# Row numbers of routed tiles: by one-hot products on chip, and a new order of the tail

**Trace summary.** The page is one execution under the profiler, slowest core; times in us unless marked ns, Lnnn a source line. Parts: engine busy times, 40 slices in busy tenths (PEclk is TensorE's granted clock), DMA queues, the critical chain, the costliest instruction groups (busy, mean ns, idle before and its releaser), DMA issues. The chain is left out here.

```text
span 758.0 us, 14532 instructions
## 1 busy us (share of the span) xinstructions
PE 631.4 (83%) x4778; PEld 428.1 (56%) x4778; DVE 522.8 (69%) x1246; ACT 479.3 (63%) x1460; POOL 269.7 (36%) x388
## 2 busy tenths in 40 slices
PE   6657787798787999968799966789976989999993
PEld 3324444464453466536445744554655479999992
DVE  2829999969699887869888977888762313434342
ACT  2558999898687779978777998687763311111110
POOL 0075451122586310436840100103002235666653
PEclk9877899999698999958989998999997899999997
DMA  4498057510012593000159670001000176877720
GB/s 144 113 353 242 22 120 116 114 24 0 1 29 50 127 180 70 2 0 1 29 119 163 98 242 1 1 29 36 1 29 1 54 268 220 303 264 247 253 71 0
DMA packets 54506, 78.42 MB, mean 103 GB/s; under 512 B 10231, under 2 KB 41725, under 8 KB 52608
## 3 DMA queue, kind: packets, MB, share of 16 engines
q1 hardware_dynamic: 45728, 64.50, 32.5%
q10 hardware_dynamic: 4880, 6.16, 2.7%
q0 software_dynamic: 3824, 6.83, 2.7%
HBM read 58.06 MB, written 22.15 MB: 106 GB/s over the span
## 5 line engine op out<-in xcount | busy, mean ns | idle before, releaser
L1218 ACT ACTIVATE w_exp<-banks_ps,mneg 128x256 f32<-128x256 f32 (+3 forms) x512 | 272.2, 566 | 29.8 <-DVE mneg L1438 27.4
L1438 DVE TENSOR_REDUCE mneg<-banks_ps 128x1 f32<-128x384 f32 (+3 forms) x352 | 213.4, 628 | 14.8 <-PE banks_ps L865 14.4
L863 PE MATMUL banks_ps<-w_exp 96*128 96x256 bf16 (+3 forms) x512 | 128.7, 320 | 60.0 <-ACT w_exp L1218 52.7
L863 PEld LDWEIGHTS banks_ps<-w_exp 96*128 96x128 bf16 x512 | 45.4, 102 | 134.9 <-ACT w_exp L1218 85.7
L1218 ACT ACTIVATION_READ_ACCUMULATOR w_exp<-banks_ps,mneg 128x1 f32 x512 | 121.3, 241 | 0.0
L1468 DVE SCALAR_TENSOR_TENSOR w_exp<-w_exp,ratio 128x128 f32<-128x128 f32 (+3 forms) x172 | 104.8, 635 | 2.1
L865 PE MATMUL banks_ps<-mask,identb 128*128 128x128 bf16 (+2 forms) x352 | 91.0, 258 | 0.0
L1078 PE MATMUL banks_ps<-tables,w_exp 128*128 128x128 f32 x736 | 85.9, 275 | 0.0
L1078 PEld LDWEIGHTS banks_ps<-tables,w_exp 128*128 128x128 f32 x736 | 84.1, 192 | 0.1
L884 PE MATMUL banks_ps<-ident,w_exp 128*128 128x128 f32 x429 | 73.1, 293 | 2.1 <-ACT logits L1179 1.1
L884 PEld LDWEIGHTS banks_ps<-ident,w_exp 128*128 128x128 f32 x429 | 53.2, 153 | 18.6 <-issue 9.6
(11 more groups left out here) (166 smaller groups left out, 1204.7 us busy)
## 6 DMA issues: line engine op xcount, KB each, us to landing
w_exp<-w_up_in SPq DMA_DIRECT2D x23, 1024.0 KB
w_exp<-q_parts SPq DMA_DIRECT2D x96, 128.0 KB, 7.3
slot_tokens<-x ACTq DMA_DIRECT2D x1, 4864.0 KB, 28.4
work<-x_in SPq DMA_DIRECT2D x8, 512.0 KB, 8.9
w_exp<-w_down_in SPq DMA_DIRECT2D x8, 512.0 KB, 8.7
q_parts<-w_exp SPq DMA_DIRECT2D x6, 512.0 KB
w_exp<-k_parts SPq DMA_DIRECT2D x18, 128.0 KB
gated_rows<-work SPq DMA_DIRECT2D x4, 512.0 KB, 6.8
```

What stands on the lines that cost most here:

```text
L863: nc.tensor.matmul(o[:, n], q_stack[0:KROWS, qt, (2 * g + s) * 4 + r + n, :], k_stack[0:KROWS, b % 2, 2 * g + s, 0:qt + 1, :], start=(n == ...
L1218: ins = nc.scalar.activation(probs[:, K % NPROB, s, n * w:(n + 1) * w], here[:, n * w:(n + 1) * w], ACT.Exp, bias=mneg[:, (2 * K + s) % 6, ...
L1438: nc.vector.tensor_reduce(out=mneg[:, (2 * K + s) % 6, 0:heads], in_=bank_of("bank", b, 2 * k + s)[:, 0:heads * w].rearrange("p (r k) -> p ...
```

**Old kernel.**

- time, three runs: 760.48, 762.28, 762.99 us
- span of the profiled execution: 758.0 us
- PE busy: 631.4 us, 83%
- DVE busy: 522.8 us, 69%
- ACT busy: 479.3 us, 63%
- POOL busy: 269.7 us, 36%

**Task.**

```python
# x (4, 512, 256); 16 heads in 4 groups, two softmax maps per head
diff = softmax(q1 k1^T) - lam * softmax(q2 k2^T)        # causal
out  = group_norm(diff @ v) @ Wo                        # mean/var per head over tokens and channels
x    = layernorm(x + out)
# feed-forward: top-1 of 8 experts per token, plus a shared network
gate   = sigmoid(max(x @ router.T))
routed = silu_mul((x * gate) @ w_gate_up[e]) @ w_down[e]   # e = argmax of the router
shared = silu_mul(x @ shared_gate_up) @ shared_down
x      = layernorm(x + routed + shared)
```

**Change tried.** The scatter of token numbers, its DRAM table, the fill of that table and the loads from it go. Instead each token's place is cut into a block of 32 and a position in it. VectorE makes, for each of 16 groups of 128 tokens, two 128x32 one-hot matrices of the position (one weighted by the token's line, one by the number of its group less a constant) and one 128x92 matrix that marks the block; TensorE sums their products, 32 in all, into a 32x92 result, and VectorE writes the row numbers from it with four operations. The last shared network uses the four score banks, not the three others. Task lists are kept per engine, with the tail's order of each its own. The ratio of two softmax sums is computed by two one-column operations where a group has one head.

```diff
-COPIES = 64
-FILLS = 19
+SUB = 32
+PARTS = P // SUB
+NSUB = NROUTE * PARTS
...
-SCORE_KINDS = ("bank", "start")
+SCORE_KINDS = ("bank", "start", "last_gate", "last_up", "last_down")
...
-            act.wait_ge(none_set, 1)
-            act.dma_start(slot_tokens.rearrange("(p n c) o -> p n (c o)", p=P, n=FILLS),
-                          none_yet.unsqueeze(1).to_broadcast([P, FILLS, E * COPIES])).then_inc(none_filled, 16)
...
-                elif name == "ids":
-                    t = b * QT + arg
...
-                    nc.gpsimd.indirect_dma_start(out=slot_tokens, out_offset=bass.IndirectOffsetOnAxis(ap=slot[:, t:t + 1], axis=0),
-                                                 in_=tokens_wide[:, arg], in_offset=None).then_inc(tokens_scattered, 16)
...
             sp.wait_ge(owners_done, 1)
             load_upper(0)
-            sp.wait_ge(tokens_scattered, NTOK * 16)
-            for i in range(2):
-                load_ids(i)
             load_upper(1)
             load_upper(2)
...
+                elif name == "rows":
+                    for first, end in ((0, NTOK - QT), (NTOK - QT, NTOK)):
+                        pe.wait_ge(lands_ready, 1 + first // (NTOK - QT))
+                        for t in range(first, end):
+                            for u in range(2):
+                                last = nc.tensor.matmul(here[0:SUB, 0:NSUB], onehot[:, t, u], lands[:, t], start=(t == 0 and u == 0), stop=(t == NTOK - 1 and u == 1))
...
+            def mark_columns(b):
+                for t in range(b * QT, (b + 1) * QT):
+                    nc.vector.tensor_scalar(onehot[:, t, 0], columns, rank_in[:, t:t + 1], float(t * P - NONE), ALU.is_equal, ALU.mult)
+                    nc.vector.tensor_scalar(onehot[:, t, 1], columns, rank_in[:, t:t + 1], lines[:], ALU.is_equal, ALU.mult)
...
+                if heads > 1:
+                    nc.vector.scalar_tensor_tensor(ratio[:, pair, :, 0:heads], ...)
+                else:
+                    for i in range(2):
+                        ins = nc.vector.tensor_scalar(ratio[:, pair, i, 0:1], total1[:, qt % 2, g + i, r:r + 1], neglam[:],
+                                                      inv2[:, pair, i, 0:1], ALU.mult, ALU.mult)
...
+                    for low, high in ((0, NTOK - QT), (NTOK - QT, NTOK)):
+                        if low > 0:
+                            mark_columns(b)
+                        both = [P, high - low, NSUB]
+                        nc.vector.tensor_tensor(lands[:, low:high], places.unsqueeze(1).to_broadcast(both),
+                                                lands_at[:, low:high].unsqueeze(2).to_broadcast(both), ALU.is_equal).then_inc(lands_ready, 1)
+                elif name == "onehot":
+                    mark_columns(arg)
+                elif name == "rows":
+                    dve.wait_ge(far_full, v)
+                    for n in range(PARTS):
+                        ins = nc.vector.tensor_scalar(rows_of[n * SUB:(n + 1) * SUB], here[0:SUB, n:NSUB:PARTS], float(NONE), None, ALU.add)
+                        ins.then_inc(rows_ready, 1)
...
+TAIL = {
+    "pe": [
...
+        ("logits", 2), ("retake", 3), ("logits", 3), ("last_gate", 0), ("rank", 0), ("last_up", 0), ("last_gate", 1), ("last_up", 1), ("rows", 0),
+        ("last_gate", 2), ("last_up", 2), ("last_gate", 3), ("last_up", 3), ("last_down", 0), ("last_down", 1), ("last_down", 2), ("last_down", 3),
+    ],
...
+    "dve": [
...
+        ("drain", 4), ("drain", 5), ("drain", 6), ("stat", 2), ("stat", 3), ("onehot", 0),
+        ("onehot", 1), ("onehot", 2), ("mean", 0), ("var", 0), ("project", 0), ("project", 1), ("project", 2), ("project", 3), ("top", 0),
+        ("choose", 0), ("gate", 0), ("rank", 0), ("rows", 0), ("last_hid", 0), ("last_hid", 1), ("last_hid", 2), ("last_hid", 3), ("last_down", 0),
```

More of the change, by code:

```diff
@@ L68, in link, with mark, after @@
     def link(self, ins):
+        self.after(self.mark(ins))
+    def mark(self, ins):
         self.n += 1
         ins.then_inc(self.sem, 1)
-        self.eng.wait_ge(self.sem, self.n)
+        return self.n
+    def after(self, n):
+        self.eng.wait_ge(self.sem, n)
 PER_BANK = [max(1, QT // (qt + 1)) for qt in range(QT)]
@@ L85 @@
 FIRST, MIDDLE, LAST = 0, 1, 2
[L86 to L156, removed]
@@ L168 @@
[L168 to L181, removed]
-HEAD = [("v", 0, 0)] + [("prep", _k, 0) for _k in range(5)]
[L185 to L199, removed]
@@ L200, with put @@
-MISC_TASKS = ("v", "denom", "mean", "var", "project", "retake", "logits", "rank", "shared_gate", "shared_up", "shared_down", "bias")
-def tasks_at(b, k, half=None):
+TASKS = {(kind, engine, k, half): [] for kind in range(3) for engine in ("pe", "act", "dve", "pool") for k in range(NG) for half in ("mid", "end")}
+def put(kind, engine, k, half, *tasks):
+    TASKS[kind, engine, k, half].extend(tasks)
+put(FIRST, "pe", 0, "end", ("prep", 5, 0))
+put(FIRST, "pe", 1, "end", ("prep", 6, 0))
+put(FIRST, "pe", 3, "end", ("prep", 7, 0))
@@ new lines @@
+put(FIRST, "pe", 7, "end", ("denom", 0, 0))
+put(FIRST, "pe", 16, "end", ("denom", 1, 0))
+put(FIRST, "pe", 21, "end", ("bias", 0, 0))
+put(FIRST, "pe", 30, "mid", ("denom", 2, 0))
+put(FIRST, "act", 0, "end", ("prep", 5, 0))
+put(FIRST, "act", 1, "end", ("prep", 6, 0))
+put(FIRST, "act", 3, "end", ("prep", 7, 0))
+put(FIRST, "act", 7, "end", ("denom", 0, 0))
+put(FIRST, "act", 16, "end", ("denom", 1, 0))
+put(FIRST, "act", 21, "end", ("bias", 0, 0))
+put(FIRST, "act", 30, "mid", ("denom", 2, 0))
@@ new lines @@
+put(FIRST, "dve", 20, "end", ("stat", 0, 0))
+put(FIRST, "dve", 21, "end", ("stat", 1, 0))
+put(FIRST, "pool", 37, "mid", ("residual", 0, 0))
+put(MIDDLE, "pe", 0, "end", ("v", 0, 0), ("prep", 0, 0))
+put(MIDDLE, "pe", 1, "end", ("prep", 1, 0))
+put(MIDDLE, "pe", 2, "end", ("prep", 2, 0))
+put(MIDDLE, "pe", 3, "end", ("prep", 3, 0))
+put(MIDDLE, "pe", 4, "end", ("denom", 3, 1), ("prep", 4, 0))
+put(MIDDLE, "pe", 5, "end", ("prep", 5, 0))
+put(MIDDLE, "pe", 6, "end", ("prep", 6, 0))
+put(MIDDLE, "pe", 7, "end", ("prep", 7, 0), ("denom", 0, 0))
@@ new lines @@
+put(MIDDLE, "pe", 9, "end", ("mean", 0, 1))
+put(MIDDLE, "pe", 11, "mid", ("var", 0, 1))
+put(MIDDLE, "pe", 12, "end", ("project", 0, 1))
+put(MIDDLE, "pe", 14, "end", ("project", 1, 1))
+put(MIDDLE, "pe", 15, "end", ("denom", 1, 0))
+put(MIDDLE, "pe", 16, "end", ("retake", 0, 1), ("project", 2, 1))
+put(MIDDLE, "pe", 17, "end", ("logits", 0, 1))
+put(MIDDLE, "pe", 18, "end", ("retake", 1, 1))
+put(MIDDLE, "pe", 19, "mid", ("logits", 1, 1), ("project", 3, 1))
+put(MIDDLE, "pe", 20, "end", ("retake", 2, 1))
@@ new lines @@
+put(MIDDLE, "pe", 21, "end", ("logits", 2, 1))
+put(MIDDLE, "pe", 23, "mid", ("retake", 3, 1))
+put(MIDDLE, "pe", 24, "end", ("logits", 3, 1))
+put(MIDDLE, "pe", 26, "end", ("shared_gate", 0, 1))
+put(MIDDLE, "pe", 27, "mid", ("rank", 0, 1))
+put(MIDDLE, "pe", 28, "end", ("shared_up", 0, 1))
+put(MIDDLE, "pe", 29, "end", ("shared_gate", 1, 1))
+put(MIDDLE, "pe", 30, "end", ("shared_up", 1, 1))
+put(MIDDLE, "pe", 31, "mid", ("denom", 2, 0))
+put(MIDDLE, "pe", 31, "end", ("shared_gate", 2, 1))
+put(MIDDLE, "pe", 32, "end", ("shared_up", 2, 1))
@@ new lines @@
+put(MIDDLE, "pe", 34, "mid", ("shared_gate", 3, 1))
+put(MIDDLE, "pe", 34, "end", ("shared_up", 3, 1))
+put(MIDDLE, "pe", 35, "end", ("shared_down", 0, 1))
+put(MIDDLE, "pe", 38, "end", ("shared_down", 1, 1))
+put(MIDDLE, "pe", 39, "end", ("shared_down", 2, 1))
+put(MIDDLE, "pe", 42, "mid", ("shared_down", 3, 1))
+put(MIDDLE, "act", 0, "end", ("v", 0, 0), ("prep", 0, 0))
+put(MIDDLE, "act", 1, "end", ("prep", 1, 0))
+put(MIDDLE, "act", 2, "end", ("prep", 2, 0))
+put(MIDDLE, "act", 3, "end", ("prep", 3, 0))
@@ new lines @@
+put(MIDDLE, "act", 4, "end", ("denom", 3, 1), ("prep", 4, 0))
+put(MIDDLE, "act", 5, "end", ("prep", 5, 0))
+put(MIDDLE, "act", 6, "end", ("prep", 6, 0))
+put(MIDDLE, "act", 7, "end", ("prep", 7, 0), ("denom", 0, 0))
+put(MIDDLE, "act", 10, "mid", ("centre", 0, 1), ("centre", 1, 1))
+put(MIDDLE, "act", 11, "end", ("scale", 0, 1), ("scale", 1, 1))
+put(MIDDLE, "act", 14, "end", ("x2", 0, 1))
+put(MIDDLE, "act", 15, "end", ("denom", 1, 0))
+put(MIDDLE, "act", 16, "end", ("retake", 0, 1), ("x2", 1, 1))
@@ new lines @@
+put(MIDDLE, "act", 17, "end", ("logits", 0, 1))
+put(MIDDLE, "act", 18, "end", ("x2", 2, 1), ("retake", 1, 1))
+put(MIDDLE, "act", 19, "mid", ("logits", 1, 1))
+put(MIDDLE, "act", 20, "end", ("retake", 2, 1))
+put(MIDDLE, "act", 21, "end", ("logits", 2, 1), ("x2", 3, 1))
+put(MIDDLE, "act", 23, "mid", ("retake", 3, 1))
+put(MIDDLE, "act", 24, "end", ("logits", 3, 1))
+put(MIDDLE, "act", 25, "end", ("top", 0, 1))
+put(MIDDLE, "act", 26, "end", ("shared_gate", 0, 1))
+put(MIDDLE, "act", 28, "mid", ("gate", 0, 1))
@@ new lines @@
+put(MIDDLE, "act", 29, "end", ("shared_gate", 1, 1))
+put(MIDDLE, "act", 31, "mid", ("denom", 2, 0))
+put(MIDDLE, "act", 31, "end", ("shared_gate", 2, 1))
+put(MIDDLE, "act", 34, "mid", ("shared_gate", 3, 1))
```

(214 more changed lines are left out.)

188 lines of the change are left out of this document (85 added, 103 removed).

**Outcome.** Change in run time: +1.1%.

The changed kernel took 770.51 us, the median of four runs (768.69 to 772.20), beside 762.17 us of the kernel before, now also the median of four (760.48 to 762.99): a ratio of 1.0111, 95% interval 1.0085 to 1.0137, so 8.3 us slower. The profiled executions span 769.1 and 758.0 us; the latter lies at the low end of what its kernel takes, so differences between those two traces come out some 2 to 3 us larger than between the medians.

A forecast was written before the change was run, and what follows sets the result against it. TensorE was taken to bound the kernel where the change acts last; 762.3 us plus 2.3 for the tail, less 2.0 for the fill and 1.0 for the rest of attention, gave 761.6 us, range 756.0 to 766.5.

The forecast's parts named there:

- the split ratio costs two 0.07-spaced operations for one: nothing: Attention loop: computing the ratio with two operations spaced 0.07 us apart in place of one adds no time.
- 32 columns I take as 0.09: Tail, between channel statistics and head mean: 24 VectorE marks take 2.2 us, less 0.5 idle, so 1.7 us more.
- end of the row-number loads: Tail, before the first routed tile: removing the loads (4.30 us, mostly hidden) and the wait brings back about 1.3 us.
- 32 small products: Tail, ahead of the third gate block: bf16 products on TensorE at 0.06 us each add 1.9 us.
- 2 us for the 4.86 MB fill: Kernel start: dropping the fill, which took 28.4 us on saturated DMA engines, gains 2 us.
- 1 us for less work of VectorE and GpSimd: Rest of attention: per batch a copy and a conversion less, two small operations more, four scatters off GpSimd; gains 1 us.
- slower side: Saturated start costs nobody anything; marks and products fully exposed, 4.1 us: 766.4 us. Slower by over 0.3% had chance 0.27.

**Why the prediction was wrong.**

The forecast was 761.6 us, a little faster; measured was 770.5 us, outside the range.

The ratio of the two softmax sums is computed by two one-column operations where the kernel before had a single two-column one. The main cause of the measured outcome is that this pair costs more than the single operation, 0.24 us each time and about 6.3 us of the 8.3 in all. The step that failed is "the split ratio costs two 0.07-spaced operations for one: nothing". The 0.07 us spacing came from two one-column operations that multiply by, or add, a constant. The new pair reads two per-line operands in each operation, minus lambda and the inverse sum, and one took 0.265 us, not 0.15; the pair took 0.45 us, and the subtraction behind it began 0.24 us later, 64 times. That is 15 us of VectorE's time, less what the single operation had lost in stalls while GpSimd worked (up to 2.24 us at once, the pair's operations never over 0.272): net 10 us of busy time. With one operation put back in the changed kernel, 764.4 us was measured (ratio to the kernel before 1.0028, from 1.0111); with the split alone put into the kernel before, 768.5 us (1.0083). Either way it is some 6.3 us, with about 3 us of uncertainty on either side, going by the intervals of the ratios. With the constant in place of minus lambda and the pair kept, 765.4 us (1.0054) was measured, and a pair took 0.32 us: over half of the cost goes with the second per-line operand. The Trainium skill, "VectorE: DVE Perf Modes", section Scalar operands, has a scalar operand either as a constant in the instruction or as a value read per partition. The traces here show the two kinds apart: 0.15 us with a constant against 0.20 and 0.265 us with one and two values per partition. It is not the count of arithmetic steps: an instruction with two steps and two constants, on four columns, took 0.16 us.

Why 10 us of work became about 6 us of time: VectorE is last in the attention loop only part of the time. In the changed kernel the chain that ended last runs through VectorE for 27% of the span and through ScalarE for 16%. Beside the changed kernel with one ratio operation, the way from one ratio to the next is longer by the whole 0.2 us or so after 23 of the 64 pairs and not longer at all after 14; after the others the difference is another, up or down. How much reaches the end was read from the runs and not worked out. ScalarE's waits do not show it: its exponentials waited 27.4 us for VectorE before and 40.5 us in the changed kernel, but with both costs taken away, at 760.1 us, they still waited 37.0 us. The changed kernel's ratios stood 1.5 us ahead in the first batch, 1.6 us behind at the start of the third and 2.3 us behind at the start of the fourth.

The second step that failed is the size of the 24 column marks (small one-hot matrices, 32 columns each) that VectorE makes between the channel statistics and the head mean, "32 columns I take as 0.09": they took 0.17 us each, 4.18 us together. Half of them read one per-line operand and half two, and that accounts for most of it: with one such operand the next operation starts 0.12 us later on one column and 0.15 us on 32, with two 0.18 and 0.20 us (on one column 0.32 less 0.20 and 0.45 less 0.265, from the pairs), where with constants it was 0.07 us. Exposed were 3.6 us, not 1.7. The mechanism was right: with the marks moved behind the variance, into idle time of VectorE, the kernel took 765.5 us (1.0048), 4.8 us less by the ratios and 3.3 us less by the traces. With one ratio operation and the marks moved, both costs taken away, it took 760.1 us (0.9982, 0.9966 to 0.9997).

Other terms. The end of the row-number loads was to give back 1.3 us and gave 1.05: the forecast left 0.5 us of wait ahead of the first routed tile, and 0.77 us remained. The 32 small products that sum the row numbers held TensorE for 1.43 us (forecast 1.9): right in kind, a little too dear. The 2 us for the 4.86 MB fill of the old table at the start were wrong: its removal made the first ratio about 1 us earlier, but with the fill put back the kernel took 759.98 us where it took 760.08 us without it. The 1 us for less work of VectorE and GpSimd can't be told from nothing: the change without its two costs gains 0.2%, and what makes that was not tried.

The slower side had been argued with the marks and products fully exposed and the fill worth nothing, 766.4 us. The fill came out that way and the marks dearer still; the ratio, priced at nothing, was left out of it, and that is what carried the time out of the range.

What stays open: the trace of the changed kernel differs from that of the kernel before by a stretch of half clock (1.2 GHz in place of 2.4) in the last batch. In the 6 us in front of the windows below TensorE was busy for 3.35 us in both traces. The windows (us; busy us and count of TensorE, its weight loads, VectorE, ScalarE and GpSimd; granted clock; DMA share and GB/s), first before, then after:

```profile
470.00:476.00 6.00, 4.73 (x36) 3.44 (x33) 4.75 (x16) 4.46 (x15) 0.54 (x1) 1.00 0.00 0
```

```profile
473.00:479.00 6.00, 5.39 (x22) 3.41 (x15) 2.86 (x9) 3.70 (x13) 0.00 (x0) 0.51 0.00 0
```

Four projection products took 2.05 us and not 1.10, and 2.2 us of the 7.45 us that attention lost in these two traces arose there (between two ratios 7.36 us and not 5.13). The stretch comes and goes with the same instructions: the changed kernel with one ratio operation had it (four products at 2.04 us), and with the marks moved as well, which alters nothing ahead of the end of attention, it was not there (1.10 us). Of the eight traces, all four with the pair have it, within 7 us of the same place, and one of the four with one operation. Whether the pair makes it likelier, and what brings it about, was not tried. Where both traces have it, attention ends at 572.60 us with the pair and at 567.37 us with one operation, 5.23 us apart; so the ratio costs about 5 us of trace without any help from the clock, and a part of the 6 us may be due to it only by way of the clock.

**What to carry to other kernels.**

Price a small operation by a row of the same instruction with the same kinds of operands; a row with constants says nothing of one that reads values per partition. In a tightly coupled loop, count how often a term occurs before calling it nothing: 0.24 us is small, 64 times it made most of the result. And put preparatory work behind the operations that other engines wait for, where the engine idles anyway, not ahead of them.
